# One layer of attention and mixture of experts on eight cores: clearing stores, W3 casts and first weights reordered ahead of attention

## The chip, the cores and the metric

The kernel runs on the eight cores of one Trainium2 chip. Every core computes one of eight sequences (2048 tokens of width 1024) with the same program and the same weights; the cores exchange nothing. The metric is the device time in microseconds (us) of the slowest core. Smaller is better.

## The reference, cut to what matters

```python
xn = _layernorm(x)                                   # x: (8, 2048, 1024), f32
out = x + attn(xn, Wq, Wk, Wv, Wo) + ffn(xn, Wg, W1, W2, W3)

# attn: 16 heads of 64, rotary on q and k, causal softmax, output projection
q, k, v = rotary(xn @ Wq.T), rotary(xn @ Wk.T), xn @ Wv.T
# ffn: 8 experts, the two best of each token, softmax over their two gate logits
gate_logits = jnp.einsum('bsd,ed->bse', x, Wg)
top_v, top_i = jax.lax.top_k(gate_logits, 2)
expert_out = W3[e] @ (silu(W1[e] @ x) * (W2[e] @ x))  # hidden width 2730
```

## The kernel before

Each core's 2048 tokens are 16 blocks of 128. The work runs through these stages:

1. **First sweep** (to about 158 us). A block `x` is loaded in f32 into one of six buffers `xt` by SP's queue. VectorE takes its statistics (`stats`, two blocks at a time), ScalarE the root (`deviation`), VectorE normalizes the block in place (`norm`, which raises the semaphore `v_xn` once a block). TensorE transposes it (`turn_x`, `p_xt`), ScalarE copies both the transposed block (`cols`, to `xnf`) and the rows (`rows`, to `xnr` in bf16, `a_xnr`), VectorE narrows the transposed block to bf16 (`narrow`, to `xn`). TensorE computes the gate logits (`gate`, `gate_back`) and, three blocks behind, the q and k projections of the first eight heads (`project_block(0, b)`) with the weights `wqk[0]`. VectorE applies the rotary tables (`rope`), TensorE transposes the result (`head_transposes`).
2. **Second sweep** (to about 233 us). The same projection for the other eight heads with `wqk[1]`; its results go through the staging tiles `st1` to the HBM tensor `qk1_d` in four stores of SP.
3. **Routing** (to about 263 us). VectorE computes every token's slot in `xg`, the HBM tensor of 36 blocks of 128 slots that holds the tokens sorted by expert. GpSimd then scatters the rows `xnr` into `xg`. `xg` must be zero where no token lands, so it is first cleared by 36 stores of the zero tile `zt` (semaphore `d_zero`).
4. **Attention**, then the output projection, then the experts: `w12` (W1 and W2) with the hidden values stored to `hid_d`, then W3. The weights W3 are needed in bf16: 44 DMAs of GpSimd's queue (`cast_w3`, 2 MB of f32 read and 1 MB of bf16 written each) make the copy `w3_b` in HBM, spread over the whole run so far: six in the first sweep (`NC_LN`), four in the second (`NC_QK`), six between the scatters, the rest in attention.

Every engine executes its own instruction stream in order, and a wait for a semaphore holds all that stands behind it on that engine. What sets the order around the change is how the streams are written by hand:

- **SP** (lines 313 to 345): six loads of `x`, the tables `cst`, `snt`, `rcs`, then for each of the ten remaining blocks a load and two clearing stores, then the other 16 clearing stores, then the four staging stores. A load of block b >= 6 waits for the transposes and the row copy of block b - 6, whose buffer it takes (lines 317 to 320).
- **GpSimd** (lines 434 to 464): `zt`, two small tables, the four DMAs of `wqk[0]` and the table `rcb`, four memsets of 3.5 us on `qa` and `ka0`, then the six casts, each released by `v_xn`, then `wqk[1]`, `wv` and four casts of the second sweep. A DMA that casts from f32 to bf16 runs on this queue (q0 on the page).
- **VectorE** (lines 1155 to 1171): `stats(0)`, `stats(1)`, `norm(0)`, then in the loop `norm(i // 2 + 1)`, `narrow(i)`, `stats(i // 2 + 2)`, `gate_rows(i - 1)` and `rope(0, i - 3)`.
- **ScalarE**: the roots for blocks 4 and 5 (`deviation(2)`) stand ahead of `rows(0)` and `cols(1)`.

Because TensorE's `gate` needs what ScalarE and VectorE made of the block, and `gate_back` needs `gate_rows`, which stands behind `stats` on VectorE, a block of `x` that comes late holds VectorE, then TensorE.

## Time and profile before

| | us |
|---|---|
| median of 3 runs | 2037.64 |
| lowest and highest | 2035.9 and 2047.17 |
| profiled execution | 2031.15 |
| its span, first to last instruction, slowest core (core 5) | 2029.3 |
| spans of the eight cores | 2011.2 to 2029.3 |

| stretch of core 5 | us |
|---|---|
| first sweep, to the end of its last projection | about 0 to 158 |
| second sweep, to the last staging store | 158 to 233 |
| routing | 233 to 263 |
| attention and output projection | 263 to 820 |
| experts, W1 and W2 | 820 to 1553 |
| experts, W3, gather and output | 1553 to 2029 |

The page gives busy shares of each engine over the whole span and a chain of waits followed back from the last instruction. The stretches above differ in what limits them, so a row of the first 260 us says nothing about the rest. In a timeline row the columns are: start, duration, engine, line, operation, tile written <- tile read, count, and in brackets how long the engine was idle before the row and what ended that. "SPq" and "POOL DMA" rows are the issuing of a DMA, not its transfer.

### The profile page before, as it was taken

How to read it: one execution, taken by the hardware profiler on the slowest of the kernel's cores; microseconds unless marked ns; L12 is line 12 of the kernel's file. 1: busy time of each engine (PE TensorE's matmuls, PEld its weight loads, DVE VectorE, ACT ScalarE, POOL GpSimd, SP SyncE). 2: the span in 40 equal slices, each digit the busy share in tenths (PEclk: the TensorE clock that was granted, in tenths of full speed). 3: DMA queues.
4: the chain of work that ended last, by engine and by line, in shares of the span. 5: the costliest groups of instructions: out<-in, count | busy, mean ns of one | idle time of the engine just before them, and what ended most of it. 6: DMA issues, size and time to landing. Idle time of an engine off the chain costs nothing.

```text
span 2029.3 us, 46286 instructions; the slowest of 8 cores (2011.2 to 2029.3 us)
## 1 busy us (share of the span) xinstructions
PE 1802.3 (89%) x18393; PEld 1317.8 (65%) x18393; DVE 1107.7 (55%) x2125; ACT 734.3 (36%) x1434; POOL 263.4 (13%) x358
## 2 busy tenths in 40 slices
PE   4899888898899978999999999999999998888850
PEld 3554435677677745899999999999997444333320
DVE  5878877898999822222222222222224876777744
ACT  2453215898788855233333333333332000000000
POOL 3001033200100000103010101010100000012106
PEclk8999989999999999999999999999999999999985
DMA  9898446566779588798979787886763678988999
GB/s 206 191 179 133 84 104 138 127 114 124 123 118 135 98 225 274 148 169 152 173 146 176 146 181 152 170 156 121 137 123 133 218 253 280 308 287 297 294 313 288
DMA packets 126094, 364.91 MB, mean 180 GB/s; under 512 B 21312, under 2 KB 44352, under 8 KB 118848
## 3 DMA queue, kind: packets, MB, share of 16 engines
q0 software_dynamic: 39568, 172.09, 47.1%
q1 hardware_dynamic: 61696, 111.23, 18.2%
q10 hardware_dynamic: 24624, 78.65, 11.5%
q8 instruction: 154, 2.52, 0.5%
q14 instruction: 52, 0.43, 0.1%
HBM read 430.10 MB, written 122.68 MB: 272 GB/s over the span
## 4 chain that ended last, share of the span: by engine, by line
PE 67%; DMA 17%; DVE 7%; issue 3%; ACT 3%; SPq 1%; POOL 1%; ACTq 0%; POOLq 0%; DVEq 0%
PE pp L842 22%; PE pp L885 8%; PE pp L846 7%; DMA hq<-hid_d 6%; PE pp L710 4%; PE pp L609 4%; PE pp L661 4%; DMA hid_d<-hst 4%; DVE cmx L1282 4%; PE pp L889 3%; PE pp L691 3%; PE pp L775 2%; PE pp L647 2%; DMA xt<-x 2%; PE pp L822 2%
## 5 line engine op out<-in xcount | busy, mean ns | idle before, releaser
L842 PE MATMUL pp<-w,xgT 128*128 x4928 | 562.3, 270 | 1.0 <-DVE rs L1340 1.0
L842 PEld LDWEIGHTS pp<-w,xgT 128*128 128x128 bf16 x4928 | 468.7, 98 | 42.1 <-issue 1.5
L1352 DVE TENSOR_TENSOR hid<-sil,pp 128x250 bf16<-128x250 f32 x396 | 164.1, 418 | 566.8 <-ACT sil L1031 566.8
L1282 DVE TENSOR_REDUCE cmx<-pp 128x1 f32<-128x512 f32 (+3 forms) x640 | 352.5, 604 | 62.8 <-PE pp L661 44.5
L990 ACT ACTIVATE pt<-pp 128x512 bf16<-128x512 f32 (+3 forms) x640 | 305.5, 530 | 47.0 <-PE pp L710 28.2
L1031 ACT ACTIVATE sil<-pp 128x250 f32<-128x250 f32 x396 | 149.7, 383 | 441.0 <-PE pp L842 335.5
L1378 DVE TENSOR_TENSOR yac<-yac,pp 128x512 f32<-128x512 f32 x360 | 239.0, 686 | 91.5 <-PE pp L885 67.5
L885 PE MATMUL pp<-w,hq 128*128 x896 | 208.7, 392 | 36.4 <-DMA hq<-hid_d 31.1
L661 PE MATMUL pp<-ka,qa 128*128 128x512 bf16 (+3 forms) x640 | 218.9, 354 | 19.2 <-DVE cmx L1282 14.9
L710 PE MATMUL pp<-qa,ka 128*128 128x128 bf16 x2176 | 225.4, 221 | 11.0 <-ACT qa L975 7.4
L710 PEld LDWEIGHTS pp<-qa,ka 128*128 128x128 bf16 x2176 | 158.6, 98 | 60.8 <-ACT qa L975 13.6
L885 PEld LDWEIGHTS pp<-w,hq 128*128 128x128 bf16 x896 | 87.4, 100 | 156.6 <-issue 64.5
L691 PE MATMUL pp<-va,pt 128*128 128x65 bf16 x2176 | 172.5, 195 | 12.2 <-ACT pt L990 5.8
L518 POOL DMA_DIRECT2D w<-w_l x168 | 88.9, 562 | 667.0 <-PE pp L850 566.5
L850 PE MATMUL pp<-w,xgT 128*64 128x250 bf16 x1408 | 161.8, 270 | 0.0
L846 PE MATMUL pp<-w,xgT 128*64 x1408 | 161.8, 270 | 0.0
L846 PEld LDWEIGHTS pp<-w,xgT 128*64 128x64 bf16 x1408 | 145.4, 110 | 1.6
L850 PEld LDWEIGHTS pp<-w,xgT 128*64 128x64 bf16 x1408 | 145.4, 110 | 0.0
L691 PEld LDWEIGHTS pp<-va,pt 128*128 128x128 bf16 x2176 | 121.5, 98 | 25.2 <-ACT pt L990 13.9
L609 PE MATMUL pp<-wqk,xn 128*128 128x512 bf16 x512 | 120.0, 389 | 0.0
L1020 ACT COPY hst<-pp 125x1024 bf16<-125x1024 bf16 (+1 forms) x80 | 73.8, 923 | 48.4 <-DMA hid_d<-hst 48.3
L822 PE MATMUL pp<-i128b,hid 128*125 128x128 bf16 x616 | 85.9, 221 | 3.7 <-DVE hid L1352 3.7
(176 smaller groups left out, 1952.0 us busy)
## 6 DMA issues: line engine op xcount, KB each, us to landing
w<-w_l POOLq DMA_DIRECT2D x176, 500.0 KB, 16.4
w_b<-w_l POOLq DMA_DIRECT2D x44, 1024.0 KB, 10.1
w<-w_b ACTq DMA_DIRECT2D x41, 1024.0 KB
hq<-hid_d SPq DMA_DIRECT2D x72, 512.0 KB
y_d<-yac ACTq DMA_DIRECT2D x18, 1024.0 KB, 19.5
hid_d<-hst SPq DMA_DIRECT2D x64, 256.0 KB, 10.3
xg<-zt SPq DMA_DIRECT2D x36, 256.0 KB, 8.1
xgr<-xg SPq DMA_DIRECT2D x36, 256.0 KB, 9.1
```

Of the source, the lines that this page charges most:

```text
L609: r = e.matmul(pp[:, o:o + 512], xn[:, k * T + b * 128:k * T + (b + 1) * 128], wqk[half][:, k * 1024 + n * 512:k * 1024 + (n + 1) * 512], ...
L661: r = e.matmul(pp[:, o:o + w], qa_ht[:, h, q * 128:(q + 1) * 128], ka_ht[p // NB][:, h, c * 512:c * 512 + w], start=True, stop=not last)
L691: r = e.matmul(pp[:, o:o + 65], pt[g % NPT][:, (kb - c * 4) * 128:(kb - c * 4 + 1) * 128], va_bh[:, kb, (p // NB) * 8 + h, :], start=kb == ...
L710: r = e.matmul(pp[:, oo:oo + 128], ka_ht[p // NB][:, h, kb * 128:(kb + 1) * 128], qa_ht[:, h, q * 128:(q + 1) * 128], start=True, stop=kb ...
L842: r = e.matmul(pp[:, po:po + 2 * HC], xgT[:, xo:xo + 128], w12[c % 2][k][:, bass.ds(v, 2 * HC)], start=k == 0, stop=k == KC - 1)
L846: e.matmul(pp[0:64, po:po + 2 * HC], xgT[:, xo:xo + 64], w12[c % 2][k][:, bass.ds(v, 2 * HC)], start=k == 0, stop=k == KC - 1)
L850: r = e.matmul(pp[64:128, po:po + 2 * HC], xgT[:, xo + 64:xo + 128], w12[c % 2][k][:, ex * 2 * HC:(ex + 1) * 2 * HC], start=k == 0, stop=k ...
L885: r = e.matmul(ps, hv[:, ho:ho + 128], w3[s % 2][c][:, bass.ds(v, 512)], start=c == 0, stop=c == c1 - c0 - 1)
L990: e.activation(pt[g % NPT][:, 0:w], pp[:, o:o + w], AF.Exp).then_inc(a_ex, 1)
L1282: e.reduce_max(cm_hc[:, p % 4, h ^ 1, c:c + 1], pp[:, o:o + w], axis=AX.X).then_inc(v_mx, 1)
L1352: e.tensor_tensor(hid[n % 4][:].rearrange("p (j s) -> p j s", j=2)[:, 0:w, 0:HC], sil[n % 2][:].rearrange("p (j s) -> p j s", j=2)[:, 0:w, ...
L1378: e.tensor_tensor(yj, yj, pp[:, bank * 512:(bank + 1) * 512], ALU.add).then_inc(v_y, 1)
```

## The change

Five edits, all in the first 260 us; no computing instruction is added or removed.

- SP: the 36 clearing stores move from among and behind the loads of `x` to behind the four staging stores. The table `rcs` moves from ahead of block 6 to behind block 10.
- GpSimd: the four DMAs of `wqk[0]` and `rcb` move behind the four memsets, and wait until blocks 2 and 3 of `x` have landed (`d_x[1]`).
- GpSimd: the first-sweep casts are released by `v_xn` of 8, 10, 12, 14, 16, 16 (before 6, 8, 10, 12, 14, 16), the first also by the landing of `wqk[0]`, and each further one by the landing of the one before.
- VectorE: `norm(0)` stands ahead of `stats(1)`.
- The four casts of the second sweep keep their place.

```diff
             e.dma_start(snt[:], st_in).then_inc(c_st, 16)
-            e.dma_start(rcs[:], rc_in[:, 0:304]).then_inc(c_rc, 16)
-            e.wait_ge(g_zero, 1)
-            n_z = 0
             for b in range(NXT, NB):
                 load_x(b)
-                for _ in range(2):
-                    e.dma_start(xg[n_z * 128:(n_z + 1) * 128, :], zt[:]).then_inc(d_zero, 16)
-                    n_z += 1
-            for j in range(n_z, NBLK):
-                e.dma_start(xg[j * 128:(j + 1) * 128, :], zt[:]).then_inc(d_zero, 16)
+                if b == NXT + 4:
+                    e.dma_start(rcs[:], rc_in[:, 0:304]).then_inc(c_rc, 16)
...
                             st1[g % 2][:].rearrange("p (i t) -> p i t", i=NH)).then_inc(d_st[g % 2], 16)
+            e.wait_ge(g_zero, 1)
+            for j in range(NBLK):
+                e.dma_start(xg[j * 128:(j + 1) * 128, :], zt[:]).then_inc(d_zero, 16)
...
             e.dma_start(tri[:], tri_in).then_inc(c_tri, 16)
-            for i in range(4):
-                e.dma_start(wqk[0][:, i * 2048:(i + 1) * 2048],
-                            wqk_l[0, :, i * 2048:(i + 1) * 2048]).then_inc(d_wqk[0], 16)
-            e.dma_start(rcb[:], rc_in[:, 304:560]).then_inc(c_rcb, 16)
             e.wait_ge(g_zero, 1)
...
                 e.wait_ge(g_ones, 2 * r + 2)
+            e.wait_ge(d_x[1], 32)
+            for i in range(4):
+                e.dma_start(wqk[0][:, i * 2048:(i + 1) * 2048],
+                            wqk_l[0, :, i * 2048:(i + 1) * 2048]).then_inc(d_wqk[0], 16)
+            e.dma_start(rcb[:], rc_in[:, 304:560]).then_inc(c_rcb, 16)
             m = 0
             for n in range(NC_LN):
-                e.wait_ge(v_xn, 6 + 2 * n)
+                e.wait_ge(v_xn, min(8 + 2 * n, NB))
+                if n > 0:
+                    wait_cast(m - 1)
+                else:
+                    e.wait_ge(d_wqk[0], 64)
                 cast_w3(m)
                 m += 1
...
             stats(0)
+            norm(0)
             stats(1)
-            norm(0)
```

On GpSimd's queue, the first rows after its small tables stand like this before (`wqk_99` is `wqk[0]`, `wqk_100` is `wqk[1]`, `w_b<-w_l` a cast of W3):

```order
L435 DMA i128b<-i 128x128
L436 DMA tri_s<-tri 128x256
L438 DMA wqk_99<-wqk_l 128x2048 x4
L440 DMA rcb<-rc 128x256
L444 MEMSET qa 64x4x1024 [waits g_zero]
L447 MEMSET ka_85 64x4x1024 [waits g_ones]
L444 MEMSET qa 64x4x1024 [waits g_ones]
L447 MEMSET ka_85 64x4x1024 [waits g_ones]
L427 DMA w_b<-w_l 32x16384 [waits v_xn,g_ones]
L427 DMA w_b<-w_l 32x16384 [waits v_xn] x5
L458 DMA wqk_100<-wqk_l 128x2048 [waits a_xnr,p_xt]
```

And now, on the same queue in the same place:

```order
L432 DMA i128b<-i 128x128
L433 DMA tri_s<-tri 128x256
L437 MEMSET qa 64x4x1024 [waits g_zero]
L440 MEMSET ka_85 64x4x1024 [waits g_ones]
L437 MEMSET qa 64x4x1024 [waits g_ones]
L440 MEMSET ka_85 64x4x1024 [waits g_ones]
L445 DMA wqk_99<-wqk_l 128x2048 [waits d_x1,g_ones]
L445 DMA wqk_99<-wqk_l 128x2048 x3
L447 DMA rcb<-rc 128x256
L424 DMA w_b<-w_l 32x16384 [waits d_wqk0,v_xn]
L424 DMA w_b<-w_l 32x16384 [waits d_cv0,v_xn] x3
L424 DMA w_b<-w_l 32x16384 [waits d_cv1,v_xn] x2
```

The memsets now come first, and the first weights and `rcb` after them; each cast has a second wait.

On SP's queue, the end of the loads of `x` and the staging stores before (`xt_50` to `xt_55` are the six buffers of `x`):

```order
L320 DMA xt_52<-x 128x1024 [waits a_xnr,p_xt]
L337 DMA xg<-zt 128x1024 x2
L320 DMA xt_53<-x 128x1024 [waits a_xnr,p_xt]
L337 DMA xg<-zt 128x1024 x2
L340 DMA xg<-zt 128x1024 x16
L344 DMA qk_d<-st0x 1024x1x512 [waits a_qt]
L344 DMA qk_d<-st1x 1024x1x512 [waits a_qt]
L344 DMA qk_d<-st0x 1024x1x512 [waits a_qt]
L344 DMA qk_d<-st1x 1024x1x512 [waits a_qt]
```

And now:

```order
L320 DMA xt_52<-x 128x1024 [waits a_xnr,p_xt]
L320 DMA xt_53<-x 128x1024 [waits a_xnr,p_xt]
L338 DMA qk_d<-st0x 1024x1x512 [waits a_qt]
L338 DMA qk_d<-st1x 1024x1x512 [waits a_qt]
L338 DMA qk_d<-st0x 1024x1x512 [waits a_qt]
L338 DMA qk_d<-st1x 1024x1x512 [waits a_qt]
L342 DMA xg<-zt 128x1024 [waits g_zero]
L342 DMA xg<-zt 128x1024 x35
```

The loads of `x` follow one another, and all 36 clearing stores stand behind the last staging store.

On VectorE, the start of the program before (`xt_50` and `xt_51` are blocks 0 and 1, `xt_52` and `xt_53` blocks 2 and 3):

```order
L1112 TENSOR_SCALAR lnst<-lnst 128x2
L1105 BN_STATS bns<-xt_52 128x6
L1106 BN_STATS bns<-xt_52 128x6
L1105 BN_STATS bns<-xt_53 128x6
L1106 BN_STATS bns<-xt_53 128x6
L1110 BN_AGGR lnst<-bns 128x2 x2
L1112 TENSOR_SCALAR lnst<-lnst 128x2
L1117 RECIPROCAL lnst<-lnst 128x2
L1118 SCALAR_TENSOR_TENSOR lnst<-lnst 128x2
L1121 TENSOR_SCALAR xt_50<-xt_50,lnst 128x1024
L1121 TENSOR_SCALAR xt_51<-xt_51,lnst 128x1024
```

And now:

```order
L1114 TENSOR_SCALAR lnst<-lnst 128x2
L1119 RECIPROCAL lnst<-lnst 128x2
L1120 SCALAR_TENSOR_TENSOR lnst<-lnst 128x2
L1123 TENSOR_SCALAR xt_50<-xt_50,lnst 128x1024
L1123 TENSOR_SCALAR xt_51<-xt_51,lnst 128x1024
L1107 BN_STATS bns<-xt_52 128x6
L1108 BN_STATS bns<-xt_52 128x6
L1107 BN_STATS bns<-xt_53 128x6
L1108 BN_STATS bns<-xt_53 128x6
L1112 BN_AGGR lnst<-bns 128x2 x2
L1114 TENSOR_SCALAR lnst<-lnst 128x2
```

Blocks 0 and 1 are normalized ahead of the statistics of blocks 2 and 3. TensorE's and ScalarE's rows stand in the same order as before.

## Rows read from the trace of the kernel before

**Rows 1.** The page: the chain that ended last, shares of the span by engine.

```profile
PE 67%; DMA 17%; DVE 7%; issue 3%; ACT 3%; SPq 1%; POOL 1%; ACTq 0%; POOLq 0%; DVEq 0%
```

**Rows 2.** Chain of waits, first sweep: start, duration, what.

```profile
93.27 5.62 SPq L337
...
100.15 5.83 DMA xt<-x
```

**Rows 3.** Timeline, VectorE: statistics of x that waited for a load.

```profile
25.93 0.69 DVE L1105 BATCH_NORM_STATS2 bns<-xt 128x6 f32<-128x512 f32 x1 [2.15 <-DMA xt<-x]
...
37.01 0.69 DVE L1105 BATCH_NORM_STATS2 bns<-xt 128x6 f32<-128x512 f32 x1 [2.58 <-DMA xt<-x]
...
88.66 0.69 DVE L1105 BATCH_NORM_STATS2 bns<-xt 128x6 f32<-128x512 f32 x1 [1.74 <-DMA xt<-x]
...
106.00 0.69 DVE L1105 BATCH_NORM_STATS2 bns<-xt 128x6 f32<-128x512 f32 x1 [2.19 <-DMA xt<-x]
```

**Rows 4.** Timeline, start: last memset, first two normalizations, ScalarE's root of blocks 4, 5.

```profile
16.30 3.50 POOL L447 MEMSET ka<- 64x4096 f32 x1
...
16.53 4.55 DVE L1121 TENSOR_SCALAR xt<-xt,lnst 128x1024 f32<-128x1024 f32 x2
...
28.96 0.20 ACT L902 ACTIVATE lnst<-lnst 128x2 f32<-128x2 f32 x1 [5.90 <-DVE lnst L1112]
```

**Rows 5.** Line 1121, all 16 normalizations: ns min/median/max, first and last start.

```profile
L1121 DVE TENSOR_SCALAR xt<-xt,lnst x16: 797/810/3829, 16.5 to 121.4; 128x1024 f32<-128x1024 f32 x16
```

**Rows 6.** Timeline: wqk[0] issued, first projection, last cast of the sweep, wqk[1] issued, last transposes.

```profile
2.89 2.15 POOL L438 DMA_DIRECT2D wqk<-wqk_l  x4
...
43.94 4.55 PE L609 MATMUL pp<-wqk,xn 128*128 128x512 bf16 x16
...
122.47 0.49 POOL L427 DMA_DIRECT2D w_b<-w_l  x1 [18.48 <-DVE xt L1121]
...
142.35 2.16 POOL L458 DMA_DIRECT2D wqk<-wqk_l  x4 [19.39 <-ACT xnr L907]
...
161.94 1.03 PE L599 MATMUL pp<-i128b,qkr 128*128 128x128 bf16 x8 [3.28 <-DVE qkr L1152]
```

**Rows 7.** By line, issue to landing: wqk[0], wqk[1], the ten casts of both sweeps.

```profile
DMA to landing us min/median/max: 12.8/18.8/24.9
...
DMA to landing us min/median/max: 5.3/8.7/11.6
...
DMA to landing us min/median/max: 7.8/13.6/19.2
```

**Rows 8.** Timeline, TensorE: gate and projection after the load at 106, and one block later.

```profile
109.39 2.36 PE L564 MATMUL pp<-xnf,wgr 128*8 128x128 f32 x16
...
111.68 4.81 PE L609 MATMUL pp<-wqk,xn 128*128 128x512 bf16 x16
...
117.90 1.91 PE L564 MATMUL pp<-xnf,wgr 128*8 128x128 f32 x16
...
119.75 3.63 PE L609 MATMUL pp<-wqk,xn 128*128 128x512 bf16 x16
```

**Rows 9.** Windows: PE, PEld, DVE, ACT, POOL busy, granted clock, DMA share, GB/s.

```profile
60.00:65.00 5.00, 5.00 (x21) 2.04 (x19) 2.70 (x4) 3.29 (x6) 0.00 (x0) 0.71 0.61 201
...
110.00:115.00 5.00, 5.00 (x22) 2.25 (x21) 3.62 (x6) 4.21 (x8) 0.00 (x0) 0.66 0.80 125
```

**Rows 10.** Timeline: the last 16 clearing stores issued; GpSimd's first scatter.

```profile
101.60 17.23 SPq L340 DMA_DIRECT2D xg<-zt  x16
...
263.36 1.04 POOL L476 DMA_INDIRECT xg<-xnr,slots  x1
```

**Rows 11.** DMA in 233 to 263: queue, kind: packets, MB, share; and the one issue.

```profile
q1 hardware_dynamic: 1040, 1.05, 10.4%
q8 instruction: 1, 0.02, 0.2%
...
qk_d<-st1x SPq DMA_DIRECT2D x1, 1024.0 KB, 4.7
```

**Rows 12.** Attention output written over xnr: VectorE, first and last start.

```profile
L1309 DVE TENSOR_TENSOR ao<-pp,rinv x13: 424/424/426, 333.5 to 416.5; 128x256 bf16<-128x256 f32 x13
```

## The prediction

> **What bounds the kernel now.** I read the page first for what the whole span hangs on: TensorE holds 67% of the chain that ended last, DMA 17% [rows 1]. The edits all lie in the first 260 us. They can move the end only by making that stretch shorter, since nothing in attention or the experts is touched and every later stage is released by the one before. So the second view is the chain of waits of the first sweep. There the reader is to see SP's issuing in it: clearing stores kept SP for 5.62 us from 93.27 on, the load of x behind them went at 100.15, and the chain then waits 5.83 us for it [rows 2]. Third, the timeline of VectorE shows what such loads cost: its statistics waited for x 2.15, 2.58, 1.74 and 2.19 us [rows 3]. The rest of the sweep is bound by VectorE and TensorE, which wait for each other, and stays. The statistics at 88.66 and 106.00 are one pair of blocks apart: 17.34 us, of which 2.19 are the wait [rows 3]; 15.15 us are the engines' own.
>
> **The start.** The 16 normalizations took 0.81 us in the median and 3.83 at most [rows 5]; the slow one stands at 16.53, under a memset of GpSimd that ends at 16.30 + 3.50 = 19.80, and the first two end at 21.1 [rows 4]. So here a normalization waits for the running memset. The memsets now start earlier by what was issued ahead of them, 2.15 us for the weights [rows 6] and some 0.6 for the table, and end near 17.1 (19.80 - 2.7). The statistics of blocks 0 and 1 come as before, so block 0 is normalized by 17.7 and block 1 by 18.5. But the statistics of blocks 2 and 3 (2.4), the small steps and ScalarE's root (0.9) and their normalization (2 x 0.8 + 0.3) now come behind that, to 23.7, then narrow(0), 0.6. The statistics of blocks 4 and 5 start near 24.3 against 25.93, where they waited for the load [rows 3]; the load is there in time, as no weights compete with it. ScalarE's root of blocks 4 and 5 moves with it from 28.96 [rows 4], and on it hang rows(0), cols(1) and the load of block 6. **Gain 1.6 us.** Bounds: 0, if the descriptors that GpSimd builds hold VectorE as its memsets do, and 3.2, twice that, if all of the first normalization's lead of 3 us is kept.
>
> **The first weights** are issued from 17.1 to 19.3. wqk[1], four DMAs of the same size, landed at most 11.6 us after issue; wqk[0], against six loads of x, 24.9 [rows 7]. So they land between 30 and 44. The first projection starts at 43.94 [rows 6], less 1.6 is 42.3. I take the near row, 11.6, and a little for two loads of x: 32. Cost 0, hidden by the transposes and gates of blocks 0 to 3; at the far end 44 - 42.3 = 1.7 us.
>
> The Trainium skill, page "SBUF — State Buffer", section "SBUF: two separate sides", says that GpSimd and a VectorE instruction in a two-port mode take a shared port pair as an exclusive lock, the other one blocking fully, and that GpSimd's building of DMA descriptors falls under it. For memsets the trace agrees (3.83 us against 0.81 [rows 5]). It speaks against this edit, since the descriptors of the weights now fall among the first normalizations; rival 4 says what that would do.
>
> **The waits for x.** Without the stores each load goes when its buffer is free. The waits of 1.74 and 2.19 us [rows 3] stand behind loads that stood behind stores. **Gain 1.74 + 2.19 = 3.9 us.** Of the 2.58 us I count nothing: that load went when ScalarE had copied its rows, and moves with the start; up to 0.9 more if it lands faster. Bounds 0 and 4.8.
>
> **The clock.** After the wait at 106 the granted clock was 0.66 in 110 to 115 [rows 9]; gate and projection took 2.36 and 4.81 us instead of the 1.91 and 3.63 of the next block [rows 8], 0.45 + 1.18 = 1.6 us. TensorE had idled ahead of it longer than in the pairs without a wait. **Gain 1.6 us.** Bounds: 0, if it falls elsewhere; 3.2, if the stretch of 0.71 at 60 to 65 [rows 9] goes as well.
>
> **The casts.** Call T the time of the last normalization, 122.4 before [rows 6]. The last two casts now go at T and at the landing of the first of them. The ten casts took 7.8 to 19.2 us to land [rows 7]; without clearing stores around I take 9, near the low end, so the last is done by T + 18. wqk[1] goes 20 us after T, as before (142.35), and lands at T + 20 + 1.6 + 11.6 = T + 33; TensorE wants it after the transposes at 161.94, T + 40 [rows 6, 7]. Cover 7 us, cost 0. With 15 us a cast the last lands at T + 30 and wqk[1] behind it at T + 42: 2 us.
>
> **The clearing stores** move to a stretch with 1.05 MB in 30 us, one staging store that landed 4.7 us after issue [rows 11]. At that rate 36 stores of 256 KB take 9 x 3 (landing less a fixed part of about 1.7) to 9 x 4.7 = 27 to 42 us; by the 17.23 us in which SP issued 16 of them beside a cast, 39 [rows 10]. They start behind the staging store at 237 and land at 264 to 279. GpSimd wants to scatter at 263.36 [rows 10] and waits 1 to 16 us. Behind it stand the scatters, their casts and the memset of ka1. VectorE writes attention output over xnr from 333.5 on [rows 12], 70 us after the first scatter, ScalarE waits for the stores only at its first exponentials just before, and xg is read after attention. Cost 0, cover over 50 us. The tables rcs and rcb are first needed in the routing, 100 us after they land: 0.
>
> **The sum** against the profiled execution: 1.6 + 3.9 + 1.6 = 7.1 us, 2031.15 - 7.1 = 2024.05. That execution lies 6.5 us below the median shown. Against the median: 2037.64 - 7.1 = **2030.5 us**, 0.35% less. A measurement of this kernel can tell some 0.5%, 10.2 us, from no change.
>
> **Rivals.**
> 1. *The engines' own waits take the place.* A load in time may only turn "waits for x" into "waits for TensorE". For it: the stretch at 60 to 65 has a low clock without a wait of note [rows 3, 9]. Against: 17.34 - 2.19 leaves a pace, 15.15, that both engines hold elsewhere in the sweep, so the wait is added in full. Then the start and a little more remain, 2.5 us: 2035.
> 2. *All at the high end.* The start keeps its whole lead (3.2), the 2.58 lose 0.9 (4.8), both low stretches of the clock go (3.2): 11.2 us, 2026.4. For it: one cause, VectorE early, feeds all three.
> 3. *Slower: instruction fetches behind 36 stores.* In 233 to 263 an instruction block is fetched [rows 11], while VectorE works through some 80 short instructions of the routing, all on the path. SP needed 17.23 us to get 16 stores out [rows 10]; if a fetch waits as long and nothing covers it, VectorE stands 17.2 us: 17.2 - 7.1 = +10, 2047.7. It decides from a stall of 7.1 us on. Against: those 16 stores stood in the queues at 101 to 119, and VectorE's only wait of note there is that for x.
> 4. *The start held by descriptors or weights.* Five DMAs, 2.7 us of issuing, hold the first normalizations: the start loses 1.1 instead of gaining 1.6, and the rest is 4.4: 2033.2. The weights at their far end would give 7.1 - 1.7, 2032.2. What the Trainium skill's page "SBUF — State Buffer" says of the lock would give the first, if it binds at descriptors; the rows show it at memsets alone.
>
> **How the numbers follow.** Forecast (gain 5 to 10) 0.45; rival 1 0.20; rival 2 0.23; rival 3 0.05; rival 4 0.07. The range takes all but rival 3: below, 11.2 us and some 3 for the scatter of medians whose runs lie 11 us apart, 2023; above, a gain of nothing, 2038. Faster by over 0.5%: rival 2 and the forecast's edge, 0.27. Slower: rival 3 and some scatter, 0.06. Within 0.5%: 0.67.
>
> **What the profile after would show.** Statistics of blocks 4 and 5 near 24.3, not waiting for x; no wait for x over 0.5 us from 50 on; the last normalization near 115 instead of 122.4; the last staging store near 226 instead of 233; GpSimd waiting for the clearing stores some us before its first scatter; attention and all later stages as long as before. Wrong would be: a first projection that waits for its weights, a second sweep that starts late, VectorE standing in the routing, or a lead at 226 that is gone by the end.

## The result, and the profile after

Over 22 runs each, the changed kernel takes 2034.57 us in the median (2028.08 at least) and the kernel before 2040.38 us (2032.7 at least). The ratio is 0.997 with a 95% interval from 0.9959 to 0.9982, so 6.1 us less (3.7 to 8.4). The forecast was 7.1 us less. Runs in which the cores of one die were slowed (three of the changed kernel's 22) are left out of every ratio here.

The profiled execution of the changed kernel took 2037.96 us, more than the 2031.15 us of the profiled one before. Single executions of one kernel scatter by more than the effect, so the two ends can't be set against each other. What can be compared is the same mark in the first 260 us of both traces. The slowest core was core 5 before and is core 3 after; its rows follow.

The page, chain that ended last [rows 1]:

```profile
PE 66%; DMA 17%; DVE 9%; issue 4%; ACT 3%; POOL 1%; ACTq 0%; another core or an unknown queue 0%; SPq 0%; DVEq 0%; POOLq 0%
```

SP's issuing is down to 0% in it (1% before). Timeline of the start, all engines (columns as in [rows 4]):

```profile
10.15 0.20 ACT L904 ACTIVATE lnst<-lnst 128x2 f32<-128x2 f32 x1 [8.11 <-DVE lnst L1114]
...
10.78 7.36 DVE L1123 TENSOR_SCALAR xt<-xt,lnst 128x1024 f32<-128x1024 f32 x2
...
13.66 3.94 POOL L440 MEMSET ka<- 64x4096 f32 x1
...
14.29 1.94 PE L557 MATMUL pp<-i128f,xt 128*128 128x128 f32 x8 [14.29 <-DVE xt L1123]
...
17.89 2.12 POOL L445 DMA_DIRECT2D wqk<-wqk_l  x4 [0.30 <-POOL ka L440]
...
21.07 0.20 ACT L904 ACTIVATE lnst<-lnst 128x2 f32<-128x2 f32 x1 [10.72 <-DVE lnst L1114]
...
21.18 1.05 ACT L917 COPY xnf<-pp 128x512 f32<-128x512 f32 x2
...
23.76 0.69 DVE L1107 BATCH_NORM_STATS2 bns<-xt 128x6 f32<-128x512 f32 x1
...
38.75 0.69 DVE L1107 BATCH_NORM_STATS2 bns<-xt 128x6 f32<-128x512 f32 x1 [6.52 <-DMA xt<-x]
```

The first two normalizations stand at 10.78 instead of 16.53 [rows 4], and the statistics of blocks 4 and 5 at 23.76 instead of 25.93 [rows 3]: 2.2 us early. One pair later the lead is lost on these two cores: blocks 6 and 7 come at 38.75 instead of 37.01, after a wait for x of 6.52 us where before it was 2.58 [rows 3]. By line, from issue to landing, the first weights (L445) and then the four loads of x issued from 28.0 to 44.9 (L320):

```profile
DMA to landing us min/median/max: 6.7/11.5/17.2
...
DMA to landing us min/median/max: 3.9/6.6/9.3
```

The chain of waits shows which load it is, that of block 7, issued at 29.90 (the 9.3 us are block 6's, issued at 28.00):

```profile
29.90 8.83 DMA xt<-x
```

From there on the timeline of the sweep is free of long waits for x. VectorE's statistics of blocks 8, 12 and 14, the last normalization, and SP around 60 us:

```profile
56.47 0.69 DVE L1107 BATCH_NORM_STATS2 bns<-xt 128x6 f32<-128x512 f32 x1
...
61.08 4.92 SPq L334 DMA_DIRECT2D rcs<-rc  x1
...
66.09 0.38 SPq L320 DMA_DIRECT2D xt<-x  x1
...
86.85 0.69 DVE L1107 BATCH_NORM_STATS2 bns<-xt 128x6 f32<-128x512 f32 x1
...
101.91 0.68 DVE L1107 BATCH_NORM_STATS2 bns<-xt 128x6 f32<-128x512 f32 x1
...
114.91 1.53 DVE L1123 TENSOR_SCALAR xt<-xt,lnst 128x1024 f32<-128x1024 f32 x2
```

The last two pairs are 101.91 - 86.85 = 15.06 us apart, where 17.34 stood before; the forecast of the engines' own pace was 15.15. The windows answering to [rows 9]:

```profile
60.00:65.00 5.00, 5.00 (x32) 2.76 (x31) 4.08 (x6) 4.67 (x8) 0.00 (x0) 1.00 0.91 114
...
110.00:115.00 5.00, 5.00 (x42) 3.49 (x41) 4.25 (x8) 3.86 (x8) 0.00 (x0) 1.00 0.00 0
```

Both low stretches of the granted clock (0.71 and 0.66 before) are at 1.00, which is the upper of its two levels, 2.4 GHz, throughout. That holds for this core. Cores 0, 1, 4 and 5 wait some 2 us for x at blocks 10 and 11, and behind that their granted clock is 0.66 to 0.72 in 75 to 80. And behind the long wait at blocks 6 and 7 it is 0.50, the lower level of 1.2 GHz, in 40 to 45 on all eight cores. Then the casts, the second weights and the end of the second sweep, in the timeline of GpSimd, TensorE and SP [rows 6, 10]:

```profile
116.73 0.49 POOL L424 DMA_DIRECT2D w_b<-w_l  x1 [14.56 <-DVE xt L1123]
...
125.09 0.49 POOL L424 DMA_DIRECT2D w_b<-w_l  x1 [7.87 <-DMA w_b<-w_l]
...
136.62 2.15 POOL L460 DMA_DIRECT2D wqk<-wqk_l  x4 [11.04 <-ACT xnr L909]
...
156.19 0.62 PE L601 MATMUL pp<-i128b,qkr 128*128 128x128 bf16 x8 [3.28 <-DVE qkr L1154]
...
227.32 0.51 SPq L338 DMA_DIRECT2D qk_d<-st1x  x1
...
227.88 27.30 SPq L342 DMA_DIRECT2D xg<-zt  x36
...
256.58 1.24 POOL L473 MEMSET va<- 128x256 bf16 x1 [50.32 <-DVE tab L1267]
...
260.85 1.04 POOL L478 DMA_INDIRECT xg<-xnr,slots  x1 [3.04 <-DMA xg<-zt]
```

The last staging store is issued at 227.32 instead of 233.01, 5.7 us earlier. A mark of one core in one execution carries the scatter of that core, so all comparisons of kernels below are of means over the eight cores (start us of the same row in each core's timeline):

| mean of eight cores, us | before | after |
|---|---|---|
| statistics of blocks 4, 5 | 28.1 | 23.9 |
| statistics of blocks 6, 7 | 40.5 | 38.9 |
| statistics of blocks 10, 11 | 75.8 | 73.1 |
| statistics of blocks 14, 15 | 111.0 | 104.3 |
| last normalization | 124.7 | 117.5 |
| **last staging store ("the mark")** | 236.8 | 230.1 |
| first scatter | 267.2 | 263.6 |

By the mark the change gains 6.7 us; the whole kernel gained 6.1. The two traces by themselves would not have shown that the lead lasts. From the mark to ScalarE's first exponential both take 96.5 us, but at VectorE's first residual row 4.7 us of the lead are left (721.6 before, 716.9 after) and at the first silu 2.2 (821.7, 819.5). Between the first exponential and the first residual row the kernel before took 388.3 us and the changed one 390.3; all ten traced kernels with the stores moved lie between 386.9 and 391.0. Whether the change costs 1 or 2 us in attention is therefore open.

The table also says something that core 5 had not: before, core 5 stood at 233.0 at the mark, the earliest of the eight (the others 235.3 to 238.4), though it ended last. It alone had blocks 2 and 3 of `x` in time, and its first normalization got in at 16.53, where the other seven started theirs at 20.1, behind the last memset.

### The profile page after: what moved, and what is told of

Same layout as the page of the kernel before. It is cut to its first block, busy times and chain, and to the rows that moved or that the text cites. A ratio compares the mean times of both kernels' runs of the same rounds, so it can differ in the third digit from the quotient of the medians.

```text
span 2036.2 us, 46292 instructions; the slowest of 8 cores (2018.9 to 2036.2 us)
## 1 busy us (share of the span) xinstructions
PE 1803.0 (89%) x18393; PEld 1316.6 (65%) x18393; DVE 1106.2 (54%) x2125; ACT 733.7 (36%) x1434; POOL 263.3 (13%) x358
## 4 chain that ended last, share of the span: by engine, by line
PE 66%; DMA 17%; DVE 9%; issue 4%; ACT 3%; POOL 1%; ACTq 0%; another core or an unknown queue 0%; SPq 0%; DVEq 0%; POOLq 0%
PE pp L844 20%; PE pp L887 7%; PE pp L848 7%; DMA hq<-hid_d 7%; DMA hid_d<-hst 5%; PE pp L611 5%; PE pp L712 5%; PE pp L663 4%; DVE cmx L1284 3%; PE pp L891 3%; PE pp L693 3%; PE pp L777 2%; PE pp L649 2%; PE pp L824 1%; PE pp L566 1%
## 5 line engine op out<-in xcount | busy, mean ns | idle before, releaser
L992 ACT ACTIVATE pt<-pp 128x512 bf16<-128x512 f32 (+3 forms) x640 | 305.3, 531 | 47.2 <-PE pp L712 28.1
```

The costliest lines, as they stand in the source:

```text
L992: e.activation(pt[g % NPT][:, 0:w], pp[:, o:o + w], AF.Exp).then_inc(a_ex, 1)
```

## The experiments

In what follows "the mark" is the mean of the eight cores at the last staging store. A ratio is to the kernel before, with its 95% interval; the changed kernel has 0.997 [0.9959, 0.9982]. At the mark the eight cores of one execution lie 3 to 8 us apart (14 in one kernel), which makes a mean of eight uncertain by 0.4 to 1.6 us (an estimate from this spread): differences of 1 or 2 us between two kernels say little by themselves. The kernels with the weights between the memsets, the old `rcs`, the old casts and the three repairs ran on a second chip, the last two kernels on a third. The kernel before takes 2040 us on the chip of the first four experiments, 2028 and 2030 on these two, and was not traced there. A ratio always compares runs of one chip; a mark of these six, set against that of the kernel before or of the changed one, compares chips as well.

Two questions were open: how much of the gain belongs to the clearing stores, and what took the start's lead away.

### The clearing stores

The changed kernel with the stores back behind the loads of x:

```diff
+            n_z = 0
...
+                for _ in range(2):
+                    e.dma_start(xg[n_z * 128:(n_z + 1) * 128, :], zt[:]).then_inc(d_zero, 16)
+                    n_z += 1
+            for j in range(n_z, NBLK):
+                e.dma_start(xg[j * 128:(j + 1) * 128, :], zt[:]).then_inc(d_zero, 16)
...
-            for j in range(NBLK):
-                e.dma_start(xg[j * 128:(j + 1) * 128, :], zt[:]).then_inc(d_zero, 16)
```

> The changed kernel with the 36 clearing stores back between and behind the loads of x. The mark is the start of the last staging store, mean of the eight cores: 236.8 us before, 230.1 us after. Theory 1 (the stores held the loads of x, and with them VectorE): waits of VectorE for x of 1 to 3 us return at the statistics of blocks 10 to 15, the mark moves back by 4 to 6 us to 234 to 236, and the time is 4 to 6 us over that of the changed kernel. Rival (the order of weights, memsets and normalizations made the lead): the mark stays within 1.5 us of 230.1.

Measured: mark 240.1, 10.0 us later than the changed kernel, where 4 to 6 were expected; ratio 0.9998 [0.9979, 1.0016]. SP again stands in their issue, and the casts pay too. Its core 5, timeline of SP, GpSimd and TensorE:

```profile
80.45 6.49 SPq L338 DMA_DIRECT2D xg<-zt  x2
...
143.34 0.85 POOL L428 DMA_DIRECT2D w_b<-w_l  x1 [15.74 <-DMA w_b<-w_l]
...
144.79 2.16 POOL L464 DMA_DIRECT2D wqk<-wqk_l  x4 [0.60 <-ACT xnr L913]
...
171.20 8.98 PE L615 MATMUL pp<-wqk,xn 128*128 128x512 bf16 x32 [6.19 <-DMA wqk<-wqk_l]
```

With stores around, the last cast of the sweep waits 15.74 us for the one before it and goes just ahead of wqk[1], whose last part lands 24.8 us after its issue (13.1 in the changed kernel); the second sweep's first projection waits 6.19 us for it, 1.3 to 6.2 on the eight cores. So the 10.0 us are two costs. At the last normalization this kernel stands at 123.4, 5.9 us behind the changed one: that is what the stores cost the first sweep here. From there to the mark it takes 116.7 us, the other eleven 112.1 to 112.6: the 4.1 us more are the second weights, late behind the casts. One cast at a time is safe only once the stores are out of the sweep.

The other way round, the kernel before with this one edit, the lines added standing behind the four staging stores:

```diff
-                for _ in range(2):
-                    e.dma_start(xg[n_z * 128:(n_z + 1) * 128, :], zt[:]).then_inc(d_zero, 16)
-                    n_z += 1
-            for j in range(n_z, NBLK):
-                e.dma_start(xg[j * 128:(j + 1) * 128, :], zt[:]).then_inc(d_zero, 16)
...
+            e.wait_ge(g_zero, 1)
+            for j in range(NBLK):
+                e.dma_start(xg[j * 128:(j + 1) * 128, :], zt[:]).then_inc(d_zero, 16)
```

> The kernel before with one part of the change alone: the 36 clearing stores behind the staging stores. Theory 1 (the stores held the loads): the mark (last staging store, mean of eight cores, 236.8 before, 230.1 after) comes to 231 to 233, and the time falls by 4 to 6 us, 0.2 to 0.3%. GpSimd waits for the stores ahead of its first scatter by 2 to 5 us and no later stage is longer. Rival (only all the edits together bring a lead): the mark stays at 235 or later.

Measured: mark 226.6, 10.2 us earlier than before and 3.5 earlier than with the whole change; ratio 0.9957 [0.9927, 0.9987]. The gain expected was 4 to 6. It is all there at the last normalization (114.3 against 124.7, 10.4 us). From block 8 on VectorE waits for x once, 0.53 us on one core, and the pairs of blocks from 10 on are 15.06 us apart. So the stores cost 10 us in the kernel before, and 5.9 plus the 4.1 of the late second weights when they are put back into the changed one. By the mark, the rest of the change costs 3.5 us; the ratios of the two kernels overlap and can't show it.

### The first weights

The changed kernel with the four DMAs of wqk[0] and that of rcb ahead of the memsets again:

```diff
+            for i in range(4):
+                e.dma_start(wqk[0][:, i * 2048:(i + 1) * 2048],
+                            wqk_l[0, :, i * 2048:(i + 1) * 2048]).then_inc(d_wqk[0], 16)
+            e.dma_start(rcb[:], rc_in[:, 304:560]).then_inc(c_rcb, 16)
...
-            e.wait_ge(d_x[1], 32)
-            for i in range(4):
-                e.dma_start(wqk[0][:, i * 2048:(i + 1) * 2048],
-                            wqk_l[0, :, i * 2048:(i + 1) * 2048]).then_inc(d_wqk[0], 16)
-            e.dma_start(rcb[:], rc_in[:, 304:560]).then_inc(c_rcb, 16)
```

> The changed kernel with the four DMAs of the first weights and rcb back ahead of the memsets, without the wait for blocks 2 and 3. Statistics of blocks 4 and 5 start at 23.9 us after and 28.1 before (means of eight cores), those of blocks 6 and 7 at 38.9 and 40.5. Theory 2 (in the changed kernel the weights in flight hold the load of block 7): blocks 4 and 5 go back to about 28, but blocks 6 and 7 wait less than the 5.7 to 7.5 us of now, at most 3, and start at 35 to 38, so that the mark is 227 to 229, ahead of the changed kernel. Rival (the load of block 7 is slow for another reason): blocks 6 and 7 start 4 us later than in the changed kernel, at about 43, and the mark is 233 to 235.

Measured: blocks 4, 5 at 28.1 (the changed kernel 23.9), but 6, 7 at 38.5 (38.9; expected 35 to 38), with waits of 1.8 to 2.1 us for x on the cores instead of 5.7 to 7.5. The load of block 7 lands in 4.1 to 4.4 us on the eight cores, where the changed kernel has 8.0 to 9.9. Mark 227.8, 2.3 us earlier; ratio 0.995 [0.9933, 0.9967]. The late weights therefore gave the start 4.2 us, and the next pair of blocks took it back.

If weights in flight hold the load of block 7, then sending them between the two pairs of memsets should keep both the early normalization and a fast load:

```diff
-            e.wait_ge(d_x[1], 32)
...
+                if r == 0:
+                    e.wait_ge(d_x[1], 32)
+                    for i in range(4):
+                        e.dma_start(wqk[0][:, i * 2048:(i + 1) * 2048],
+                                    wqk_l[0, :, i * 2048:(i + 1) * 2048]).then_inc(d_wqk[0], 16)
+                    e.dma_start(rcb[:], rc_in[:, 304:560]).then_inc(c_rcb, 16)
```

> The changed kernel with the first weights and rcb between the second and the third memset of GpSimd, still behind blocks 2 and 3 of x. Theory 2 (weights in flight hold the load of block 7; the changed kernel issues them at 17.9 to 19.9 us, and that load goes at about 30): the weights go at 10 to 12 us and have landed by 29, the wait of blocks 6 and 7 falls from 5.7 to 7.5 us to 3 or less, their statistics start at 35 to 36.5 instead of 38.9, and the last staging store (mean of eight cores) goes 2.5 to 3.5 us earlier than in the changed kernel, at 226.5 to 227.5. Rival (blocks 6 and 7 come late because of the loads' own issue or of HBM): the wait stays above 5 us and the mark at 229 or later.

Measured: blocks 4, 5 at 24.6, 6, 7 at 35.3, waits for x there 1.9 to 2.8 us; mark 223.3, 6.8 us earlier than the changed kernel (2.5 to 3.5 were expected) and 13.5 earlier than before; ratio 0.9955 [0.9938, 0.9973]. Its slowest core (2), timeline:

```profile
11.26 1.53 DVE L1124 TENSOR_SCALAR xt<-xt,lnst 128x1024 f32<-128x1024 f32 x2
...
13.28 2.12 POOL L446 DMA_DIRECT2D wqk<-wqk_l  x4 [3.24 <-DMA xt<-x]
...
16.59 7.43 DVE L1124 TENSOR_SCALAR xt<-xt,lnst 128x1024 f32<-128x1024 f32 x2
...
28.77 12.97 SPq L320 DMA_DIRECT2D xt<-x  x4
...
35.26 0.69 DVE L1108 BATCH_NORM_STATS2 bns<-xt 128x6 f32<-128x512 f32 x1 [2.25 <-DMA xt<-x]
```

GpSimd waits 3.24 us for x, no memset runs in that gap, and the first two normalizations take 1.53 us in it instead of 7.36. The weights, issued 4.6 us earlier (17.89 - 13.28), have landed by about 30.5, as the load of block 7 begins; that load lands in 4.2 to 5.1 us. The kernel with the old `rcs`, on the same chip but with the weights late, has 7.0 to 9.4 for it. Only 3.6 of the 6.8 us stand at blocks 6 and 7. Some of the rest is the clock, as the granted clock in 40 to 45 is 0.66 to 1.00 here instead of 0.50; what else adds up behind it was not isolated.

### The order of the start

The changed kernel with the first normalization behind the statistics of blocks 2 and 3:

```diff
-            norm(0)
             stats(1)
+            norm(0)
```

> The changed kernel with stats(1) ahead of norm(0) again on VectorE. Theory 3 (the early normalization brings nothing, since ScalarE's copy of block 0 stands behind the second root, which waits for stats(1); in the changed kernel TensorE transposes block 0 at 14.3 to 17.9 us but the copy starts at 21.2): the copy of block 0 starts at about 19 to 21, the statistics of blocks 4 and 5 within 1 us of 23.9, and the mark within 1 us of 230.1. Rival (my prediction's account of the start, by which the order of VectorE gives some of the lead): statistics of blocks 4 and 5 at 25 to 26 and the mark at 231 to 232.

Measured: blocks 4, 5 even earlier (21.6, against 23.9 and more than the 1 us expected), then a wait for x of 8.4 to 8.9 us and blocks 6, 7 at 38.7 (38.9). Mark 229.2 (230.1); ratio 0.9989 [0.9965, 1.0013]. In the changed kernel the order decides nothing, as the weights in flight set the time of block 7 either way. The ratio alone could not say so; its interval overlaps that of the changed kernel.

This kernel also issues its weights while the first normalizations run, which the changed one hardly does (17.89 to 20.55, between normalizations that end at 18.14 and start at 21.70). Core 3, timeline:

```profile
17.44 1.53 DVE L1123 TENSOR_SCALAR xt<-xt,lnst 128x1024 f32<-128x1024 f32 x2
17.45 2.80 POOL L445 DMA_DIRECT2D wqk<-wqk_l  x4 [0.30 <-POOL ka L440]
```

The normalizations keep their 0.81 us (one of four takes 0.86). GpSimd's issuing pays: 2.80 us for the four DMAs instead of 2.12, the first of them 0.92 instead of 0.54, on all eight cores.

### The table rcs

Its load goes behind that of the sine table again, at the start:

```diff
+            e.dma_start(rcs[:], rc_in[:, 0:304]).then_inc(c_rc, 16)
...
-                if b == NXT + 4:
-                    e.dma_start(rcs[:], rc_in[:, 0:304]).then_inc(c_rc, 16)
```

> The changed kernel with the table rcs loaded ahead of block 6 again. Theory 4 (rcs behind block 10 holds SP: its issue took 3.6 to 6.3 us at about 61, the load of block 11 went at 66, and VectorE waited about 2 us for it on six of eight cores): the waits at blocks 10 and 11 are gone, their statistics start 1.5 to 2 us earlier than 73.1 (mean of eight), and the last staging store goes at 228 to 228.7 instead of 230.1. Rival (that wait comes from the cast at 56 us, whatever SP does): waits and mark as in the changed kernel.

Measured: mark 226.9, 3.2 us earlier (1.4 to 2.1 were expected); ratio 0.9974 [0.9959, 0.9989]. Where rcs stands behind the load of block 10, its issue occupies SP for 3.3 to 7.4 us on the eight cores, and the load of block 11 goes only then. Most of that is no loss: without rcs there, the load of block 11 goes 4.1 us behind that of block 10 on every core, as it waits for its buffer. With rcs it goes 4.1 to 7.9 us behind, 5.7 in the mean, so the delay is 0 to 3.8 us. Timeline of SP, core 1 of the changed kernel:

```profile
59.94 0.33 SPq L320 DMA_DIRECT2D xt<-x  x1
60.32 6.22 SPq L334 DMA_DIRECT2D rcs<-rc  x1
66.64 11.09 SPq L320 DMA_DIRECT2D xt<-x  x2
```

VectorE's wait for x at blocks 10, 11 was about 2 us on six of the eight cores and is 0 to 1.2 us without rcs there. That and the mark show that it costs; 0.7 of the 3.2 us stand already at blocks 6, 7, ahead of it, and belong to the scatter of single executions, to the other chip or to something that was not isolated.

### The casts

The old triggers, without the wait for the cast before:

```diff
-                e.wait_ge(v_xn, min(8 + 2 * n, NB))
-                if n > 0:
-                    wait_cast(m - 1)
-                else:
-                    e.wait_ge(d_wqk[0], 64)
+                e.wait_ge(v_xn, 6 + 2 * n)
```

> The changed kernel with the casts of the first sweep released as before, by v_xn of 6, 8, 10, 12, 14, 16 and nothing else. Theory 5 (with the clearing stores away the casts have room and their place matters little): the statistics from block 8 on within 1 us of the changed kernel, the last staging store within 1 us of 230.1. Rival (one cast at a time and later is what keeps the loads of x quick): statistics of blocks 8 to 11 later by 2 us or more, the mark at 232 or later.

Measured: mark 235.0, 4.9 us later than the changed kernel; ratio 1.0011 [0.9988, 1.0035]. Core 1, timeline of GpSimd and VectorE, and then the landing of the loads of x issued from 20 to 50:

```profile
31.92 0.53 POOL L424 DMA_DIRECT2D w_b<-w_l  x1 [11.38 <-DVE xt L1119]
...
47.94 0.69 DVE L1103 BATCH_NORM_STATS2 bns<-xt 128x6 f32<-128x512 f32 x1 [15.71 <-DMA xt<-x]
...
DMA to landing us min/median/max: 9.1/13.5/18.0
```

So the forecast of this run, that the casts' place matters little, was wrong. Behind a cast sent while the late weights are still coming that load lands in 16.2 to 18.2 us, and VectorE waits 13.8 to 15.9 us, on seven cores. On the eighth (core 7) the cast goes at 32.3, also ahead of the last weights at 34.1, yet the load lands in 7.0 us, VectorE waits 4.7 and the mark is 224.5; why it escapes is not known. The new triggers are no gain that was seen by itself: they avoid what late weights and a cast would cost together. So the wait at blocks 6, 7 follows what else is in flight at 30 us: 2.6 to 4.6 us of wait before, 5.7 to 7.5 with late weights, 13.8 to 15.9 with late weights and a cast (seven cores of eight).

### Repairs together

Weights between the memsets, rcs early, normalization behind both statistics (the last three diffs but the one of the casts):

> Three repairs in one: the changed kernel with the weights between the memsets, rcs ahead of block 6, and stats(1) ahead of norm(0). If theories 2, 3 and 4 hold and add up, the last staging store (mean of eight cores, 230.1 in the changed kernel, 226.6 with the clearing stores moved alone) goes at 223 to 226, and the time is 0.4 to 0.8% below that of the kernel before. Rival (they overlap, as the first sweep is paced by VectorE and TensorE): 226 or later, no better than the stores alone.

Measured: blocks 4, 5 at 26.6, mark 226.2, ratio 0.9964 [0.9948, 0.9979]: the rival's case. That is 2.9 us later than with the weights' edit alone, and 3.1 later than the next kernel, which differs in the order of the start only. So with the weights between the memsets this order does matter: the 3 us gap of GpSimd is where the first normalization would have fitted.

The same without the edit of the order:

> The changed kernel with two repairs that each gave a lead alone (last staging store, mean of eight cores: changed kernel 230.1, weights between the memsets 223.3, rcs ahead of block 6 226.9). If they act at different places (the load of block 7, the load of block 11), they add up: 223.3 less 1 to 2.5, 221 to 222.5, waits of at most 0.5 us at blocks 10 and 11, time 0.5 to 0.8% below the kernel before. Rival (rcs in front of block 6 delays the tables and blocks 2 to 5, so that the weights start later, as they did at 12 to 13 us where three repairs were joined): 224 or later.

Measured: mark 223.1 against 223.3 without the rcs edit (221 to 222.5 were expected), ratio 0.9951 [0.9934, 0.9968]. The two repairs don't add up. The wait at blocks 10, 11 was down to 0.74 us in the mean once the weights were moved, and is 0.41 here, so there was little left for rcs to give.

Last, ScalarE. The timeline after shows TensorE's transposes of block 0 at 14.29 and ScalarE's copy of them only at 21.18, behind the root of blocks 2 and 3 at 21.07: ScalarE works in the order written. The edit on top of the last one, with `rows(i)` also ahead of `deviation(i // 2 + 2)`:

```diff
-            deviation(1)
...
                     cols(i)
+                    if i == 0:
+                        deviation(1)
```

> As the kernel with two repairs, and on ScalarE the copies go ahead of the roots: cols(0) ahead of deviation(1), and rows(i) ahead of deviation(i // 2 + 2). Theory 6 (ScalarE's root of blocks 4 and 5, at 27.5 us, holds rows(0) and with it the load of block 6, although block 0 was transposed at 13 to 15): the load of block 6 goes at 17 to 20 instead of 28, the statistics of blocks 6 and 7 no longer wait for x more than 1 us and start at 32 to 34, and the last staging store goes 1 to 3 us earlier than in the kernel with two repairs. Rival (the loads then meet the weights in flight at 13 to 28 us and delay them, and the first projection waits): first projection no earlier than 41 us and no gain.

Its core 2, timeline of ScalarE and of SP's queue:

```profile
14.16 0.59 ACT L917 COPY xnf<-pp 128x512 f32<-128x512 f32 x1 [3.37 <-PE pp L557]
...
15.89 1.03 ACT L909 CAST xnr<-xt 128x1024 bf16<-128x1024 f32 x1
...
17.01 23.26 SPq L320 DMA_DIRECT2D xt<-x  x4
```

Measured: the copy stands at 14.16 and the load of block 6 goes at 17.01 instead of 28. The rest of the expectation was missed: blocks 6, 7 come at 34.8, after waits of 2.5 to 3.4 us. The mark is 222.7 (223.1), ratio 0.9946 [0.9926, 0.9966]. The early load meets the weights, as the rival said, and lands in 9.2 to 13.5 us, but still in time. The pair needs block 7 too, whose load still hangs on rows(1) behind a root and goes at 29.8; an early load of block 6 alone brings nothing that stands out of the scatter.

### All kernels side by side

| kernel | blocks 4, 5 | blocks 6, 7 | 14, 15 | mark | ratio to before |
|---|---|---|---|---|---|
| before | 28.1 | 40.5 | 111.0 | 236.8 | 1 |
| the change | 23.9 | 38.9 | 104.3 | 230.1 | 0.997 |
| stores back | 24.1 | 39.6 | 110.0 | 240.1 | 0.9998 |
| stores alone | 28.3 | 39.3 | 101.3 | 226.6 | 0.9957 |
| weights first | 28.1 | 38.5 | 102.4 | 227.8 | 0.995 |
| normalization old | 21.6 | 38.7 | 103.8 | 229.2 | 0.9989 |
| weights between memsets | 24.6 | 35.3 | 98.0 | 223.3 | 0.9955 |
| rcs old | 24.0 | 38.2 | 101.5 | 226.9 | 0.9974 |
| casts old | 23.9 | 45.9 | 109.6 | 235.0 | 1.0011 |
| three repairs | 26.6 | 37.3 | 101.0 | 226.2 | 0.9964 |
| between + rcs | 24.5 | 35.3 | 97.7 | 223.1 | 0.9951 |
| between + rcs + ScalarE | 24.4 | 34.8 | 97.6 | 222.7 | 0.9946 |

Two readings. The best five versions are about 0.5% below the kernel before, and each has its whole interval below 1; against the changed kernel they were not timed in pairs, and their intervals overlap its own, so that three of them beat it is seen at the mark (6.8 to 7.4 us for the three with the weights between the memsets, the normalization early, across chips), and not shown by the time. And the lead at the mark is larger than the ratio: with the weights between the memsets it is 13.5 us at the mark, 14.3 at the first residual row of VectorE (721.6 before, 707.3) and 15.1 at the first silu (821.7, 806.6), but some 9 us in the ratio (0.0045 of 2028 or 2040; 5.5 to 12.6 by its interval). It is not spent in attention. The two traces come from different chips, and on the second one the kernel before is 12 us faster, so part of the 13.5 may be the chip. How much was not settled.

## Why the prediction was nearly right, and where it was wrong

The gain was forecast within a microsecond (7.1 us less; measured 6.1, 3.7 to 8.4), but that is partly luck, as errors of the sum cancelled. By the marks, moving the stores alone gains 10.2 us where 5.5 (3.9 of waits, 1.6 of clock) were counted, and all the rest costs 3.5 where a gain of 1.6 was counted. The time itself, 2030.5, came out 4.1 us too low, mostly because the kernel before has a median of 2040.38 in 22 runs and not the 2037.64 of the three shown.

**The waits for x** (forecast 3.9 us). Start of the same row, core 5 before and core 3 after:

| | before | after | difference | step |
|---|---|---|---|---|
| blocks 6, 7 | 37.01 | 38.75 | +1.74 | |
| 8, 9 | 55.09 | 56.47 | +1.38 | 0.36 |
| 10, 11 | 71.78 | 71.72 | -0.06 | 1.44, clock at 60 to 65 |
| 12, 13 | 88.66 | 86.85 | -1.81 | 1.75, wait of 1.74 [rows 3] |
| 14, 15 | 106.00 | 101.91 | -4.09 | 2.28, wait of 2.19 [rows 3] |
| last normalization | 120.64 | 114.91 | -5.73 | 1.64, clock at 110 to 115 |
| last staging store | 233.01 | 227.32 | -5.69 | |

Each wait of [rows 3] came back in full, so rival 1, that the engines' own waits take its place, fell. As a price of the clearing stores in the kernel before, however, 3.9 plus 1.6 for the clock was **mis-sized**: moving them alone gives 10.2. The reason is not that core 5 was read. It was 3.4 us ahead of the mean of eight already at blocks 6, 7 (37.01 against 40.5), and from there to its last normalization it took 83.6 us, the mean 84.3; the kernel with the stores alone takes 75.0. So core 5 had 8.6 us to lose there, and the forecast counted 5.5 of them, because it took only the waits that the trace puts down to x and one low stretch of the clock. The steps from blocks 6 to 8 and 8 to 10 took 18.08 and 16.69 us on core 5, with 0.2 us of waits for x, and take 16.56 and 15.33 with the stores alone: 2.9 us that carried no such mark. The second of them holds the low clock at 60 to 65, which the step on the clock had in its upper bound only.

**"The first weights … Cost 0, hidden"** is the step that failed. The projection never waited for them, as forecast (first projection at 45.69 on core 3), and a bound of 1.7 us was all that the step allowed. But the consumer of the weights was not the one in danger. They were issued from 17.89 on, the last landed 17.2 us after its issue, about 36.6, and the load of block 7, issued at 29.90, landed in 8.83 us, at 38.73, where VectorE's wait of 6.52 us ends. Moving the weights back (that load in 4.1 to 4.4 us, the wait 1.8 to 2.1) or forward between the memsets (4.2 to 5.1 us, 1.9 to 2.8) both show it.

**The start** (forecast 1.6). Blocks 4 and 5 came 2.2 us earlier on the profiled cores and 4.2 in the mean, not waiting for x, as said; here reading core 5 did matter, which alone had started its first normalization at 16.53 and not at 20.1. And the way there was not the one described. Block 0 was normalized not at 17.7 but at 14.1: its normalization got in at 10.78 and ran together with a memset, 7.36 us for two (on four cores it started at 14.29, 4.19 for two). And the step "ScalarE's root of blocks 4 and 5 moves with it", with all that hangs on it, left out that ScalarE's root of blocks 2 and 3 stands ahead of the first copy, so that TensorE idles although block 0 was transposed at 14.29. The gain was then lost at blocks 6, 7: core 5 to core 3, 37.01 to 38.75, a loss of 1.7; in the mean of eight 1.5 of the 4.2 us were left (40.5 to 38.9).

**The clock** (forecast 1.6, bound 3.2). On the two cores compared the high end was right. The low stretch of 60 to 65 went as well as the one at 110 to 115; gate and projection there now take what [rows 8] show for the undisturbed block:

```profile
105.29 1.91 PE L566 MATMUL pp<-xnf,wgr 128*8 128x128 f32 x16
...
107.13 3.63 PE L611 MATMUL pp<-wqk,xn 128*128 128x512 bf16 x16
```

The two stretches gave 1.44 and 1.64 us, by the table above. On cores 0, 1, 4 and 5 a new low stretch came at 75 to 80, behind the wait that rcs brings, and the step had no term for that.

**The tables, "0".** This failed for rcs, which the step priced by when it is needed and not by what stands behind it in SP's queue. It was worth up to 3.2 us of the mark. What rcb costs was not tested apart.

**The casts, cost 0**, held. They landed in 7.9 to 18.7 us, 9.2 in the median (taken: 9). wqk[1] went 20 us after the last normalization, its last part landed 13.1 us after its issue, at about 151, and TensorE wanted it behind the transposes that end at 156.8: a cover of 5 us where 7 were forecast. What the step did not say is that with late weights the old triggers would have cost 4.9 us, and that with the stores still in the sweep the new ones cost 4.1.

**The clearing stores, cost 0**, held. SP issued the 36 in 27.30 us, the lower end of 27 to 42; half of them landed within 4.3 us; GpSimd waited 3.04 us (1 to 16 forecast) before its scatter at 260.85. Up to the first exponential nothing waited for that (96.5 us from the mark, before and after). The forecast that attention stays as long, and that the lead is not gone by the end, is borne out by the time, 6.1 us, and not by the two traces, as said above.

**Rival 3** (instruction fetches, 2047.7): the routing, from the last staging store to the memset of va, is 256.58 - 227.32 = 29.26 us with the stores in it, and 29.28 (262.29 - 233.01) without. It does not happen. **Rival 2** (everything at its high end, 2026.4): the clock was there on the cores compared, the start was not. **Rival 4**: its descriptor half did not appear, but in the changed kernel hardly a normalization ran beside the issuing. The kernel with the old order put them side by side, and there the normalizations kept their 0.81 to 0.86 us and the issuing grew; its second half, "weights at their far end", had the right culprit and the wrong victim, a load of x instead of the projection.

At 0.3% the result lies in the case "within 0.5%", which had 0.67.

## What to carry to other kernels

Price a moved transfer by everything that is in flight or queued beside it at its new place, not only by whether its own consumer waits: the weights' projection was never late, the load next to them was, and the 150 KB table was never needed early, the load behind it in the queue was. And size an obstacle by how much longer each repeat of the stage is than an undisturbed one, not by the waits that name the obstacle: on core 5 that measure, against the kernel with the stores alone, gives 8.6 us, where the named waits and one low stretch of the clock gave 5.5. Read the same mark on all cores too: the core that ends last may be the earliest in the stage that is changed. Where a stage has several small obstacles, expect the repairs to overlap: 6.8 and 3.2 us of the mark alone were 7.0 together.

## What the runs showed of the hardware

- **A memset and a normalization hold each other up, in both directions.** The last memset took 3.94 us while a normalization was in, 3.50 us otherwise [rows 4], and two normalizations took 7.36 to 7.43 us under memsets but 1.53 us in a gap. The Trainium skill, page "SBUF — State Buffer", section "SBUF: two separate sides", tells of an exclusive lock on a shared port pair between GpSimd and a VectorE instruction in a two-port mode; for memsets the trace agrees. The page names the building of DMA descriptors too. There the side that paid was GpSimd: issuing four DMAs took 2.80 us beside normalizations and 2.12 otherwise, while the normalizations kept 0.81 to 0.86 us.
- **Issuing a DMA can hold the engine that issues it.** A small table behind a load of x held SP for 3.3 to 7.4 us, where such issues at the start took 0.4 to 1.8, and two clearing stores held it for 6.49 us.
- **DMAs of GpSimd's queue in flight slow a plain load a lot.** A 512 KB load of x, that of block 7, landed in 4.1 to 5.1 us with the weights out of the way, in 8.0 to 9.9 beside late weights and in 16.2 to 18.2 (on seven cores) beside the weights and a cast. Whether their casting or only their bytes do it was not isolated.
- **Stores in the routing did not lengthen it**: 36 stores in 27.30 us at some 350 GB/s left it at 29.3 us from the mark to the memset of va. Only the scatter went about 3 us later.
